# A graph layer's gather stage on runs of 128 rows with tables of their own, in place of runs of 256

## The chip, the cores and the metric

The kernel runs on one core of one Trainium2 chip. The metric is the device time of one execution, in microseconds (us). Engines are named as in the profile: PE is TensorE's matmul, PEld its weight load, DVE is VectorE, ACT is ScalarE, POOL is GpSimd, and SP is SyncE, which here only issues transfers.

## The reference

There are 6250 nodes with 128 features and 206250 edges, sorted by `dst`, each with 20 attributes and a weight. Two graph layers run one after the other:

```python
# first layer: a filter per edge, summed by src
Wij = (ssp(f_ij @ W_f1 + b_f1) @ W_f2 + b_f2) * edge_weight[:, None]
agg = segment_sum(h[dst] * Wij, src)                 # h = x @ W_in2f
x = layernorm(x + ssp(agg @ W_o1 + b_o1) @ W_o2 + b_o2)
# second layer: a softmax of the edge weights over each node's edges, summed by dst
ew = exp(edge_weight - segment_max(edge_weight, dst)[dst])
alpha = ew / segment_sum(ew, dst)[dst]
agg = segment_sum(alpha[:, None] * x[src], dst)
comb = normalize(0.5 * (x @ W_self + b_self + normalize(agg) @ W_nb + b_nb))
x = layernorm(x + layernorm(comb) * gamma + beta)
```

## The kernel before

Nodes are cut into 49 blocks of 128. The edge rows, sorted by `dst`, lie in DRAM as `meta_by_dst`: weight, source, destination and place, 16 bytes a row, 206848 rows of which the last 598 are padding whose source is the padding node 6272. A *window* is a run of rows that belongs to one block of destinations; it starts at the block's first row plus a multiple of its length, so only a block's last window reaches over into rows that belong to another block, and these drop out. The number of windows is fixed when the kernel is built, at a bound that holds for any data: 854 windows of 256 rows (`NW2`). Those beyond the last real one are clamped to the last rows of the array, all padding, and marked with a node number that matches nothing. Counted from the inputs, 831 windows of 256 rows are real here, and 1639 of 128 rows.

The stages come one after the other:

- **prologue** (about 0 to 110 us): `window_tables` (L121 to L153) works out each window's first row, its block's column in the sums and its first node, on DVE; they go through DRAM into `regs_dst` (read into registers by `load_rows`, L749) and, broadcast over the partitions, into `first_dst`.
- **messages** (to about 2330 us): 427 steps of four times 128 rows; PE, ACT and DVE make the messages, POOL scatters 128 rows an instruction to DRAM (L1383). Beside it, hand-placed work runs at certain *bodies* of 8 steps: `at10` and `at14` are such places.
- **sum_messages** (to about 2560 us): loads message runs of 512 rows and sums them by `src`; it also loads `x_nodes`.
- **first_layer_out** (to about 2670 us).
- **attention**, the gather stage (to about 4854 us): the subject of the change.
- **second_layer_out**: the rest.

In attention a step is W = 2 windows of 256 rows, held as four tiles of 128 rows (K = 2 tiles a window), and there are N = 427 steps, unrolled by BODY = 8. Each engine runs its own loop over the steps, with its stages at fixed lags. In iteration m:

- SP `load` (L1649): two loads of `meta` for step m, up to eight steps ahead.
- DVE `maxima` (m-2), `classify` (m), `add` (m-6): `maxima` reduces each window's masked weights to a maximum per node (L1708), keeps a running maximum per block by a scan over the windows (L1713) and takes the drop since the window before (L1715, L1716); `classify` makes the integer source indices (L1695) and the mask of the rows that are not a node's (L1701); `add` scales the block's sums by exp(drop) and adds the window's product from PSUM (L1725), one instruction a window, at a column from a register.
- POOL `gather` (m): four indirect DMAs of 128 rows of 512 bytes from `x1_dram` into one of eight `xg` buffers (L1673). It waits for the indices of step m and for the `total` of step m-8.
- PE `transposes` (m-4, L1754), `weights` (m-1, L1745 and L1746), `total` (m-5, L1764): the product of the transposed exponentials with the gathered rows. The two tiles of a window accumulate in PSUM, both windows in one bank, and the bank alternates from step to step.
- ACT `exponentials` (m-3): one Exp of 128x256 a window (L1799) and one of 128x2 for the drops (L1800); `evacuate` (m-4): one 128x512 copy (L1806).

Of the kernel before, what the change touches and what calls it, by code (L numbers as in the profile page):

```python
# [5 lines left out]
ALU = mybir.AluOpType  # L6
# [45 lines left out]
Q2 = -(-NW2 // P)  # L52
QS = 2
# [155 lines left out]
def prologue(nc, t, a):  # L209

    with ExitStack() as ctx:
# [24 lines left out]
        in_row, n_ge, start_col, start_row = sb("in_row", [NBLK, 4]), sb("n_ge", [NBLK, 2]), sb("start_col_dst", [NBLK, 1]), sb("start_row", [P, NBLK + 1])  # L236
# [34 lines left out]
        def _(sp):  # L271
# [34 lines left out]
            for k in range(2):  # L306
                sp.dma_start(t.regs_dst[0:1, k, :], t.ints_dram_dst[2 * k:2 * k + 1, :]).then_inc(loaded["tables"], 16)
# [441 lines left out]
def load_rows(nc, sp, tab, row, first, n, most):  # L749

    _, values = nc.values_load_multi_w_load_instructions(tab[0:1, row, bass.ds(first, n)], engines=[sp.engine], min_val=0,
                                                         max_val=most, skip_runtime_bounds_check_because=ROWS_OK)
    return values
# [167 lines left out]
def messages(nc, t):  # L921

    with ExitStack() as ctx:
# [31 lines left out]
        tiles = table_tiles(sb, QS, "src")  # L955

# [13 lines left out]
        def _(sp):  # L970
# [28 lines left out]
            def load_tables(q):  # L999
# [3 lines left out]
                for k in range(2):  # L1003
                    sp.dma_start(t.regs_src[0:1, k, units], t.ints_dram_src[q, k:k + 1, 0:n]).then_inc(tables_in, 16)
# [18 lines left out]
            def at14():  # L1023
                sp.wait_ge(tables_in, 96)
                after_scatter(0)
# [25 lines left out]
            for i in range(BODIES * BODY, N):  # L1051
                step(i // BODY * BODY, i % BODY, N, [(0, load)])

        @block.vector
        def _(dve):
# [114 lines left out]
            def at10():  # L1170
                v.memset(t.sums[:, :], 0.0).then_inc(cleared, 1)
                dve.wait_ge(cleared, 1)

# [203 lines left out]
        def _(pool):  # L1377
# [6 lines left out]

            steps(pool, N, (0, scatter))
# [4 lines left out]
def sum_messages(nc, t, x_in):  # L1390

    with ExitStack() as ctx:
# [7 lines left out]
        def _(sp):  # L1400
# [7 lines left out]
            sp.dma_start(t.regs_dst[0:1, 1, :], t.ints_dram_dst[1:2, :]).then_inc(dst_loaded, 16)  # L1408
# [4 lines left out]
            sp.wait_ge(dst_loaded, 16)  # L1413
# [190 lines left out]
def attention(nc, t):  # L1604
# [4 lines left out]
    with ExitStack() as ctx:  # L1609
# [9 lines left out]
        W, K = STEP // 2, 2  # L1619
        N = NW2 // W  # L1620
# [8 lines left out]
        new, diff, shrink = ([sb(f"{x}{u}", [P, W]) for u in range(BODY)] for x in ("new_max", "diff", "shrink"))  # L1629
        fresh = sb("fresh", [P, P * Q2])  # L1630
# [6 lines left out]
        def has_batch(j, u):  # L1637
# [4 lines left out]
        (source_ok, local_ok, other_ok, w_made, top_ok, below_ok, new_ok, diff_ok, ew_ok, ewT_made, ewT_ok, sum_made, sum_added,  # L1642
         start_ok) = (sem(x) for x in ("source_ok", "local_l1_ok", "other_ok", "w_made", "top_ok", "minus_top_ok", "new_ok", "diff_ok", "ew_ok",
# [4 lines left out]
        def _(sp):  # L1648
            def load(j, u):  # L1649
                i = j + u  # L1650
                wait(sp, w_made, i - BODY + 1)
                rows = load_rows(nc, sp, t.regs_dst, 0, W * i, W, ET - G2)
                for w in range(W):
                    sp.dma_start(meta[u][:, K * w:K * w + K, :].rearrange("p k d -> p (k d)"),
                                 t.meta_by_dst[bass.ds(rows[w], G2), :].rearrange("(p k) d -> p (k d)", p=P)).then_inc(loaded[u], 16)
# [4 lines left out]
        def _(pool):  # L1660
# [4 lines left out]
            def gather(j, u):  # L1665
# [3 lines left out]
                if not isinstance(j, int) or i >= BODY:  # L1669
                    pool.wait_ge(sum_made, i - BODY + 1)  # L1670
# [9 lines left out]
        def _(dve):  # L1680
# [3 lines left out]
            chain.then(v.memset(new[BODY - 1][:, :], NONE))  # L1684

            chain.then(v.memset(fresh[:, 0:1], 1.0))
            chain.then(v.tensor_tensor(fresh[:, 1:], t.first_dst[:, 1:], t.first_dst[:, 0:P * Q2 - 1], ALU.not_equal))
            chain.then(v.tensor_scalar(fresh[:, :], fresh[:, :], 2 * NONE, -NONE, ALU.mult, ALU.add))

            def classify(j, u):  # L1690
# [5 lines left out]
                v.tensor_tensor(local[b][:, :].rearrange("p (w k) -> p w k", w=W), meta[u][:, :, 2].rearrange("p (w k) -> p w k", w=W),  # L1696
                                t.first_dst[:, bass.ds(W * i, W)][:, :, None].to_broadcast([P, W, K]), ALU.subtract).then_inc(local_ok, 1)
# [6 lines left out]
            def maxima(j, u):  # L1704
# [7 lines left out]
                before = new[(u - 1) % BODY][:, W - 1:W]  # L1712
                v.tensor_tensor_scan(new[u][:, :], fresh[:, bass.ds(W * i, W)], below[u][:, :], before, ALU.max, ALU.min).then_inc(new_ok, 1)  # L1713
                dve.wait_ge(new_ok, i + 1)
                v.tensor_scalar(diff[u][:, 0:1], new[u][:, 0:1], before, 0.0, ALU.subtract, ALU.min)  # L1715
                v.tensor_scalar(diff[u][:, 1:2], new[u][:, 1:2], new[u][:, 0:1], 0.0, ALU.subtract, ALU.min).then_inc(diff_ok, 1)  # L1716

            def add(j, u):
                i, b = j + u, u % 2
                at = load_rows(nc, dve, t.regs_dst, 1, W * i, W, (NBLK - 1) * MSG)  # L1720
                dve.wait_ge(sum_made, i + 1)
                for w in range(W):
                    wait(dve, sum_added, i * W + w)
                    sums = t.sums[:, bass.ds(at[w], MSG)]
                    v.scalar_tensor_tensor(sums, sums, shrink[u][:, w:w + 1], ps_sum[b][:, w * 256:w * 256 + MSG], ALU.mult, ALU.add).then_inc(sum_added, 1)  # L1725
# [11 lines left out]
        def _(pe):  # L1737
# [19 lines left out]
            def total(j, u):  # L1757
# [3 lines left out]
                wait(pe, sum_added, W * (i - 1))  # L1761
                for k in range(STEP):
                    at = k // K * 256
                    last = nc.tensor.matmul(ps_sum[b][:, at:at + MSG], share[b][:, k, :], xg[u][:, k, :], start=(k % K == 0), stop=(k % K == K - 1))  # L1764
                last.then_inc(sum_made, 1)
# [23 lines left out]
        def _(act):  # L1789
# [3 lines left out]
            def exponentials(j, u):  # L1793
                i, b = j + u, u % 2
                act.wait_ge(diff_ok, i + 1)
                wait(act, ewT_made, i - 1)
                for w in range(W):
                    cols = slice(w * K * P, (w + 1) * K * P)
                    s.activation(grown[b][:, cols], ps_w[b][:, cols], ACT.Exp, bias=new[u][:, w:w + 1])  # L1799
# [261 lines left out]
```

## Time and profile before

| | us |
|---|---|
| median of 3 runs (lowest, highest) | 4962.13 (4950.53, 4973.18) |
| the profiled execution's own time | 4960.44 |
| its span, first to last instruction | 4958.8 |
| attention, first gather to last | 2681.8 to 4828.3 |
| busy: PE, PEld, DVE, ACT, POOL | 3934, 3500, 3366, 2397, 3340 |
| granted TensorE clock, mean | 0.88 |

The trace holds every instruction with its start and duration. "Idle before" is the time in which an engine did nothing ahead of an instruction, and the releaser is what ended it. "issue" means that the engine waited for nothing that the profile shows. A matmul on float32 operands appears as two MATMUL records, so a step's four matmuls of L1764 are eight records.

### The profile page before, as it was taken

How to read it: one execution, taken by the hardware profiler on the slowest of the kernel's cores; microseconds unless marked ns; L12 is line 12 of the kernel's file. 1: busy time of each engine (PE TensorE's matmuls, PEld its weight loads, DVE VectorE, ACT ScalarE, POOL GpSimd, SP SyncE). 2: the span in 40 equal slices, each digit the busy share in tenths (PEclk: the TensorE clock that was granted, in tenths of full speed). 3: DMA queues.
4: the chain of work that ended last, by engine and by line, in shares of the span. 5: the costliest groups of instructions: out<-in, count | busy, mean ns of one | idle time of the engine just before them, and what ended most of it. 6: DMA issues, size and time to landing. Idle time of an engine off the chain costs nothing. (4 is left out here: it accounts for less than half of the span.)

```text
span 4958.8 us, 126155 instructions
## 1 busy us (share of the span) xinstructions
PE 3934.3 (79%) x31076; PEld 3499.8 (71%) x31105; DVE 3366.0 (68%) x14150; ACT 2396.9 (48%) x5836; POOL 3339.9 (67%) x3494
## 2 busy tenths in 40 slices
PE   5888889997799999995897777777777777777762
PEld 3776679986688888885776666666666666666652
DVE  4777778875688888774876666666666665656647
ACT  5776767775577777773453222222222222222221
POOL 3677777777777777775002777777777777777771
PEclk8999999998899999997996888888888888888875
DMA  7223245542455555553741222222222222222252
GB/s 219 58 62 73 62 118 140 143 110 68 123 143 143 143 143 143 141 140 104 245 145 48 54 54 54 54 54 54 54 54 54 54 54 54 54 54 54 54 47 32
DMA packets 715184, 453.00 MB, mean 91 GB/s; under 512 B 546214, under 2 KB 579145, under 8 KB 714780
## 3 DMA queue, kind: packets, MB, share of 16 engines
q1 hardware_dynamic: 605404, 210.14, 19.6%
q0 software_dynamic: 109664, 241.51, 17.4%
q8 instruction: 48, 0.79, 0.1%
q14 instruction: 68, 0.56, 0.0%
HBM read 326.90 MB, written 140.88 MB: 94 GB/s over the span
## 5 line engine op out<-in xcount | busy, mean ns | idle before, releaser
L1383 POOL DMA_INDIRECT messages<-msg,place x1708 | 1659.8, 972 | 563.2 <-issue 508.8
L1673 POOL DMA_INDIRECT xg<-x_nodes,source x1708 | 1627.2, 953 | 530.2 <-issue 512.4
L1764 PE MATMUL ps_l<-xg,ewT 128*128 128x129 f32 x3416 | 598.2, 328 | 583.2 <-DMA xg<-x_nodes,source 552.8
L1806 ACT COPY ewT<-ps_ewT 128x512 f32<-128x512 f32 x427 | 249.9, 585 | 1542.8 <-PE ps_ewT L1754 1540.8
L1764 PEld LDWEIGHTS ps_l<-xg,ewT 128*128 128x128 f32 x3416 | 501.5, 225 | 686.2 <-issue 686.1
L1745 PE MATMUL ps_w<-ident,meta_l 128*128 128x128 f32 x3416 | 756.7, 350 | 8.8 <-DVE other L1701 8.8
L1745 PEld LDWEIGHTS ps_w<-ident,meta_l 128*128 128x128 f32 x3416 | 667.9, 243 | 47.9 <-DVE other L1701 9.2
L1246 PE MATMUL ps_filter<-weights,soft 128*128 128x128 f32 x3416 | 509.4, 294 | 130.0 <-DVE soft L1094 127.4
L1246 PEld LDWEIGHTS ps_filter<-weights,soft 128*128 128x128 f32 x3416 | 426.0, 196 | 240.8 <-DVE soft L1094 186.6
L1708 DVE TENSOR_REDUCE top<-ps_w 128x2 f32<-128x512 f32 x427 | 294.5, 690 | 417.1 <-PE ps_w L1746 412.7
L1101 DVE SCALAR_TENSOR_TENSOR msg<-ps_filter,meta_ring,hdst 128x128 f32<-128x128 f32 x1708 | 479.5, 343 | 143.3 <-PE ps_filter L1246 137.2
L1725 DVE SCALAR_TENSOR_TENSOR sums<-sums,shrink,ps_l 128x129 f32 x854 | 298.3, 349 | 349.4 <-PE ps_l L1764 257.9
L1227 PE MATMUL ps_pre<-filtT,w 128*128 128x128 f32 x3416 | 492.9, 290 | 0.0
L1227 PEld LDWEIGHTS ps_pre<-filtT,w 128*128 128x128 f32 x3416 | 433.3, 199 | 0.0
L1746 PE MATMUL ps_w<-minus_big,other 128*128 128x128 bf16 x1708 | 422.3, 247 | 0.0
L917 PE MATMUL ps_sum_early<-msg_in_early,member_src_early 128*128 128x128 f32 x3360 | 420.6, 279 | 0.0
L917 PEld LDWEIGHTS ps_sum_early<-msg_in_early,member_src_early 128*128 128x128 f32 x3360 | 396.5, 193 | 5.0 <-issue 1.8
L1235 PE MATMUL ps_hdst<-h,memberT 128*128 x5124 | 365.3, 223 | 0.0
L1799 ACT ACTIVATE ew<-ps_w,new_max 128x256 f32<-128x256 f32 x854 | 360.5, 478 | 0.1
L1329 ACT COPY filtT<-ps_T 128x128 f32<-128x128 f32 x427 | 113.2, 265 | 508.0 <-PE ps_T L1218 478.4
L1754 PE MATMUL ps_ewT<-ident,ew 128*128 128x128 f32 x1708 | 345.8, 340 | 0.0
L1701 DVE TENSOR_SCALAR other<-ids,local_l 128x128 bf16<-128x128 bf16 x1708 | 334.8, 276 | 15.2
(324 smaller groups left out, 6751.7 us busy)
## 6 DMA issues: line engine op xcount, KB each, us to landing
msg_in_early<-messages SPq DMA_DIRECT2D x420, 258.0 KB
msg_in_late<-messages SPq DMA_DIRECT2D x192, 258.0 KB, 2.8
messages<-msg,place POOLq DMA_INDIRECT x1708
xg<-x_nodes,source POOLq DMA_INDIRECT x1708
f_ones<-filters_by_dst SPq DMA_DIRECT2D x854, 20.0 KB
meta_ring<-meta_by_dst SPq DMA_DIRECT2D x854, 4.0 KB
meta_l<-meta_by_dst SPq DMA_DIRECT2D x854, 4.0 KB
filters_by_dst<-in_edge_attr POOLq DMA_DIRECT2D x1, 4640.0 KB, 55.4
```

Source lines behind the costliest of these rows:

```text
L917: last = nc.tensor.matmul(z.ps[x % 2][:, d * P:d * P + D], z.member[x % 2][:, d, c, :], z.msg[x % z.ring][:, d, c, 0:D], start=(c == 0), s ...
L1101: last = v.scalar_tensor_tensor(msg[:, u, k, 0:D], ps_filter[:, k, :], meta[:, u, k, 0:1], hdst[b][:, k, :], ALU.mult, ALU.mult)
L1227: last = nc.tensor.matmul(ps_pre[b][:, k, :], t.w1[:, k, :], filtT[b][:, :], start=True, stop=True)
L1235: last = nc.tensor.matmul(ps_hdst[:, k, :], memberT[b][:, k, :], table[:, bass.ds(blocks[u][k // K] + part * D, D)], start=(part == 0), st ...
L1246: last = nc.tensor.matmul(ps_filter[:, k, :], act1[b][:, k * P:(k + 1) * P], t.weights[:, 1, :], start=False, stop=True, skip_group_check= ...
L1383: pool.indirect_dma_start(t.messages, bass.IndirectOffsetOnAxis(ap=place[:, u, k:k + 1], axis=0), msg[:, u, k, :], None).then_inc(scattere ...
L1673: pool.indirect_dma_start(xg[u][:, k, 0:D], None, t.x1_dram, bass.IndirectOffsetOnAxis(ap=source[u][:, k:k + 1], axis=0)).then_inc(gathere ...
L1745: nc.tensor.matmul(to, meta[u][:, k, 0:1].to_broadcast([P, P]), t.ident[:, :], start=True, stop=False, skip_group_check=True)
L1746: last = nc.tensor.matmul(to, other[b][:, k, :], t.minus_big[:, :], start=False, stop=True, skip_group_check=True)
L1754: last = nc.tensor.transpose(ps_ewT[b][:, k * P:(k + 1) * P], grown[b][:, k * P:(k + 1) * P], t.ident[:, :])
L1764: last = nc.tensor.matmul(ps_sum[b][:, at:at + MSG], share[b][:, k, :], xg[u][:, k, :], start=(k % K == 0), stop=(k % K == K - 1))
L1799: s.activation(grown[b][:, cols], ps_w[b][:, cols], ACT.Exp, bias=new[u][:, w:w + 1])
```

## The change

Attention works on windows of 128 rows: W = STEP = 4 windows a step, one tile each, `NW1` = 1660 windows and N = 415 steps. The windows get tables of their own (`ints_fine`, `nodes_fine`; `Q1` = 13 windows a partition in place of 7): `window_tables` is called a third time at `at10` of messages, SP stores the tables at `at14`, and sum_messages loads them into `regs_fine` and `first_fine` where it loaded one row of `regs_dst` before. In each step there are four loads of `meta` of 128 rows in place of two of 256, four adds in place of two, four Exp of 128x128 in place of two of 128x256, a Relu ahead of the last Exp, and one or two subtractions in place of two. The four products no longer accumulate: each goes to its own half bank, the two banks are both used in every step, and `total` waits for the step before's adds of the same bank. The tables that registers are read from now have their two rows in two partitions. The first layer's own windows stay at 256 rows.

```diff
+NW1 = windows(P, STEP)
+Q1 = -(-NW1 // P)
...
+        fine_tiles = (tiles[0], [sb(f"{x}_fine", [P, Q1]) for x in ("wb", "bc", "pad", "s", "s2")],
+                      [m[:, :, :, :].rearrange("p d c e -> p (d c e)")[:, 0:Q1 * NBLK].rearrange("p (q b) -> p q b", b=NBLK) for m in z.member])
...
             def at14():
+                sp.wait_ge(fine_ok, 1)
+                for k in range(2):
+                    sp.dma_start(t.ints_dram_fine[k, :].rearrange("(p q) -> p q", p=P), fine_ints[:, k, :]).then_inc(fine_stored, 16)
+                sp.dma_start(t.nodes_dram_fine.rearrange("(p q) -> p q", p=P), fine_nodes[:, :]).then_inc(fine_stored, 16)
                 sp.wait_ge(tables_in, 96)
...
             def at10():
                 v.memset(t.sums[:, :], 0.0).then_inc(cleared, 1)
                 dve.wait_ge(cleared, 1)
+                dve.wait_ge(fine_numbered, 1)
+                window_tables(nc, chain, fine_tiles, t, t.start_dst, P, Q1, 0, ET - P, fine_ids, fine_ints, fine_nodes)
+                v.memset(t.dve_junk[:, 0:1], 0.0).then_inc(fine_ok, 1)
...
+            nc.gpsimd.iota(fine_ids[:, :], pattern=[[1, Q1]], base=0, channel_multiplier=Q1, allow_small_or_imprecise_dtypes=True).then_inc(fine_numbered, 1)
             steps(pool, N, (0, scatter))
...
-            sp.dma_start(t.regs_dst[0:1, 1, :], t.ints_dram_dst[1:2, :]).then_inc(dst_loaded, 16)
+            for k in range(2):
+                sp.dma_start(t.regs_fine[k:k + 1, :], t.ints_dram_fine[k:k + 1, :]).then_inc(dst_loaded, 16)
+            sp.dma_start(t.first_fine[:, :], t.nodes_dram_fine[None, :].to_broadcast([P, P * Q1])).then_inc(dst_loaded, 16)
...
-        W, K = STEP // 2, 2
-        N = NW2 // W
+        W = STEP
+        N = NW1 // W
...
-                rows = load_rows(nc, sp, t.regs_dst, 0, W * i, W, ET - G2)
+                rows = load_rows(nc, sp, t.regs_fine, 0, W * i, W, ET - P)
                 for w in range(W):
-                    sp.dma_start(meta[u][:, K * w:K * w + K, :].rearrange("p k d -> p (k d)"),
-                                 t.meta_by_dst[bass.ds(rows[w], G2), :].rearrange("(p k) d -> p (k d)", p=P)).then_inc(loaded[u], 16)
+                    sp.dma_start(meta[u][:, w, :], t.meta_by_dst[bass.ds(rows[w], P), :]).then_inc(loaded[u], 16)
...
-                    pool.wait_ge(sum_made, i - BODY + 1)
+                    pool.wait_ge(sum_made, 2 * i - (2 * BODY - 2))
...
-            chain.then(v.tensor_tensor(fresh[:, 1:], t.first_dst[:, 1:], t.first_dst[:, 0:P * Q2 - 1], ALU.not_equal))
+            chain.then(v.tensor_tensor(fresh[:, 1:], t.first_fine[:, 1:], t.first_fine[:, 0:P * Q1 - 1], ALU.not_equal))
...
-                v.tensor_scalar(diff[u][:, 0:1], new[u][:, 0:1], before, 0.0, ALU.subtract, ALU.min)
-                v.tensor_scalar(diff[u][:, 1:2], new[u][:, 1:2], new[u][:, 0:1], 0.0, ALU.subtract, ALU.min).then_inc(diff_ok, 1)
+                if u == 0:
+                    v.tensor_tensor(diff[u][:, 0:1], before, new[:, at:at + 1], ALU.subtract)
+                    v.tensor_tensor(diff[u][:, 1:W], new[:, at:at + W - 1], new[:, at + 1:at + W], ALU.subtract).then_inc(diff_ok, 1)
+                else:
+                    v.tensor_tensor(diff[u][:, :], new[:, at - 1:at + W - 1], new[:, at:at + W], ALU.subtract).then_inc(diff_ok, 1)
...
-                at = load_rows(nc, dve, t.regs_dst, 1, W * i, W, (NBLK - 1) * MSG)
-                dve.wait_ge(sum_made, i + 1)
+                at = load_rows(nc, dve, t.regs_fine, 1, W * i, W, (NBLK - 1) * MSG)
                 for w in range(W):
+                    half, col = w // 2, w % 2 * 256
+                    if w % 2 == 0:
+                        dve.wait_ge(sum_made, 2 * i + (half + 1))
                     wait(dve, sum_added, i * W + w)
                     sums = t.sums[:, bass.ds(at[w], MSG)]
-                    v.scalar_tensor_tensor(sums, sums, shrink[u][:, w:w + 1], ps_sum[b][:, w * 256:w * 256 + MSG], ALU.mult, ALU.add).then_inc(sum_added, 1)
+                    v.scalar_tensor_tensor(sums, sums, shrink[u][:, w:w + 1], ps_sum[half][:, col:col + MSG], ALU.mult, ALU.add).then_inc(sum_added, 1)
...
-                wait(pe, sum_added, W * (i - 1))
                 for k in range(STEP):
-                    at = k // K * 256
-                    last = nc.tensor.matmul(ps_sum[b][:, at:at + MSG], share[b][:, k, :], xg[u][:, k, :], start=(k % K == 0), stop=(k % K == K - 1))
-                last.then_inc(sum_made, 1)
+                    half, col = k // 2, k % 2 * 256
+                    if k % 2 == 0:
+                        wait(pe, sum_added, W * (i - 1) + 2 * (half + 1))
+                    last = nc.tensor.matmul(ps_sum[half][:, col:col + MSG], share[b][:, k, :], xg[u][:, k, :], start=True, stop=True)
+                    if k % 2 == 1:
+                        last.then_inc(sum_made, 1)
...
+                s.activation(lost[u][:, :], diff[u][:, :], ACT.Relu).then_inc(lost_ok, 1)
                 for w in range(W):
-                    cols = slice(w * K * P, (w + 1) * K * P)
-                    s.activation(grown[b][:, cols], ps_w[b][:, cols], ACT.Exp, bias=new[u][:, w:w + 1])
-                s.activation(shrink[u][:, :], diff[u][:, :], ACT.Exp).then_inc(ew_ok, 1)
+                    cols, at = slice(w * P, (w + 1) * P), 1 + W * u + w
+                    s.activation(grown[b][:, cols], ps_w[b][:, cols], ACT.Exp, bias=new[:, at:at + 1])
+                act.wait_ge(lost_ok, i + 1)
+                s.activation(shrink[u][:, :], lost[u][:, :], ACT.Exp, scale=-1.0).then_inc(ew_ok, 1)
...
-        t.regs_src, t.regs_dst = sb("regs_src", [1, 2, NSUM], I32), sb("regs_dst", [1, 2, P * Q2], I32)
+        t.regs_src, t.regs_dst = sb("regs_src", [2, NSUM], I32), sb("regs_dst", [2, P * Q2], I32)
```

## Rows read from the trace of the kernel before

**Rows 1.** Busy time by stretch (engines, granted clock, DMA share, GB/s).

```profile
2350.00:2370.00 20.00, 10.72 (x71) 10.28 (x70) 8.15 (x40) 4.65 (x17) 0.00 (x0) 0.74 0.98 288
...
2800.00:4740.00 1940.00, 1422.34 (x9260) 1292.50 (x9258) 1175.18 (x5020) 547.16 (x1544) 1469.83 (x1543) 0.82 0.23 54
...
4780.00:4800.00 20.00, 11.55 (x72) 10.24 (x72) 9.08 (x39) 4.10 (x12) 15.12 (x17) 0.83 0.93 40
```

**Rows 2.** The gathers L1673: durations in ns, starts, what ended the idle time before.

```profile
L1673 POOL DMA_INDIRECT xg<-x_nodes,source x1708: 947/952/1085, 2681.8 to 4828.3; - x190
  issue: 512.4, 1681
  DVE source L1695: 17.8, 27
```

**Rows 3.** Who waited for whom, 2900 to 4800 us (total us, times, longest).

```profile
PE ps_l L1764 <- DMA xg<-x_nodes,source: 511.3, 377, 4.0
...
DVE sums L1725 <- PE ps_l L1764: 208.5, 190, 2.7
```

**Rows 4.** Timeline of DVE over one step without a wait.

```profile
3504.32 0.16 DVE L1695 CAST source<-meta_l 128x4 int32<-128x4 f32 x1
...
3505.67 0.83 DVE L1725 SCALAR_TENSOR_TENSOR sums<-sums,shrink,ps_l 128x129 f32 x2 [0.32 <-issue]
...
3507.72 0.21 DVE L1715 TENSOR_SCALAR diff<-new_max 128x1 f32<-128x1 f32 x1
3507.85 0.20 DVE L1716 TENSOR_SCALAR diff<-new_max 128x1 f32<-128x1 f32 x1
3507.97 0.16 DVE L1695 CAST source<-meta_l 128x4 int32<-128x4 f32 x1
```

**Rows 5.** Timeline of PE, L1764 at the stage's end.

```profile
4770.79 1.56 PE L1764 MATMUL ps_l<-xg,ewT 128*128 128x129 f32 x8 [2.06 <-DMA xg<-x_nodes,source]
...
4777.03 1.16 PE L1764 MATMUL ps_l<-xg,ewT 128*128 128x129 f32 x8 [1.73 <-DMA xg<-x_nodes,source]
...
4850.55 2.06 PE L1764 MATMUL ps_l<-xg,ewT 128*128 128x129 f32 x8 [4.76 <-issue]
```

**Rows 6.** SP's DMA queue, 2900 to 4700 us (packets, MB, share).

```profile
q1 hardware_dynamic: 102868, 2.97, 3.0%
```

**Rows 7.** Timeline of the stage's start.

```profile
2679.00 1.09 DVE L1687 TENSOR_TENSOR fresh<-first_dst 128x895 f32<-128x895 f32 x1
2680.13 0.63 DVE L1688 TENSOR_SCALAR fresh<-fresh 128x896 f32<-128x896 f32 x1
...
2681.81 1.01 POOL L1673 DMA_INDIRECT xg<-x_nodes,source  x1 [9.88 <-DVE source L1695]
```

**Rows 8.** The page: scatters, attention's Exp, a 128x128 copy on ACT.

```profile
L1383 POOL DMA_INDIRECT messages<-msg,place x1708 | 1659.8, 972 | 563.2 <-issue 508.8
...
L1799 ACT ACTIVATE ew<-ps_w,new_max 128x256 f32<-128x256 f32 x854 | 360.5, 478 | 0.1
L1329 ACT COPY filtT<-ps_T 128x128 f32<-128x128 f32 x427 | 113.2, 265 | 508.0 <-PE ps_T L1218 478.4
```

**Rows 9.** First and last of the dst tables in the prologue (timeline, DVE).

```profile
44.13 0.21 DVE L127 TENSOR_TENSOR n_dst<-start_row 128x49 f32<-128x49 f32 x1
...
50.93 0.38 DVE L153 TENSOR_SCALAR window_ints_dst<-bc_dst 128x7 int32<-128x7 f32 x2
```

**Rows 10.** Message tiles made on DVE (L1101) up to two moments.

```profile
100.00:480.00 380.00, 81.09 (x288) 0.93 0.30 62
100.00:520.00 420.00, 88.96 (x316) 0.93 0.29 62
```

**Rows 11.** Scatters issued on POOL (L1383) up to the same moments.

```profile
100.00:480.00 380.00, 257.59 (x266) 0.93 0.30 62
100.00:520.00 420.00, 288.08 (x298) 0.93 0.29 62
```

**Rows 12.** The waits at the start of sum_messages.

```profile
DVE local_src_late L873 <- DMA msg_in_late<-messages: 9.1, 1, 9.1
```

## What I predict, before any run of the changed kernel

> **What bounds the kernel now.** The table of busy shares doesn't single out an engine, so I read by stage. Attention is the stage that the change rewrites. In 1940 us of it PE is busy 1422, DVE 1175, ACT 547 and POOL 1470 us [rows 1]: nobody is full. Look next at what each engine's idle time ended in. POOL's is "issue" in 1681 of 1708 cases, 0.30 us each; 27 ended with the indices that DVE makes, and none with a buffer coming free [rows 2]. The others wait: PE waits for gathered rows in practically every step, and DVE waits for PE's product in half of them [rows 3]. So the stage runs at POOL's pace, one gather after another. Its pitch is (4828.3 - 2681.8) / 1707 = 1.2575 us, of which 0.952 is the instruction and 0.30 the gap [rows 2]. A step of four takes 5.03 us.
>
> The end of the stage is different, and this is easy to miss. Up to 4770.79 the totals of PE come at POOL's pace; from 4777.03 on they come 11 steps in 73.5 us, 6.68 us a step or 1.671 a gather [rows 5], while POOL goes on at 1.2575. The DMA engines are 93% busy there for 40 GB/s, against 23% for 54 GB/s before [rows 1]. That is where the real windows end: 831 windows are 1662 gathers, and gather 1662 is due at 2681.8 + 1662 x 1.2575 = 4771.8. All the gathers behind it (2 x 23 = 46) read one and the same row, the padding node's, 128 times each. My reading is that the repeated row makes the transfer itself slow, so that this tail runs at 1.671 us a gather and not at POOL's pitch. As a check, 2681.8 + 1662 x 1.2575 + 46 x 1.671 = 4848.7, and the last total starts at 4850.55 [rows 5]; the 1.9 us between are the landing. POOL has then been done for over 20 us.
>
> **The change, part by part.**
>
> *Gathers.* 1660 windows make 1660 gathers in place of 1708. 1639 are real (23 fewer: less is read over at the blocks' ends) and 21 are padding (25 fewer). If pitch and tail rate stay, the stage shortens by 23 x 1.2575 + 25 x 1.671 = 28.9 + 41.8 = 70.7 us. By the count alone, at POOL's pitch, it would be 48 x 1.2575 = 60.4; the other 10.3 is tail that no longer builds up.
>
> *DVE in each step.* In a step in which it waits for nothing, DVE takes 3507.97 - 3504.32 = 3.65 us from one L1695 to the next [rows 4]. Added: two adds at 0.83 / 2 = 0.415 each with their waits, 0.83. Two registers more to read: I bound them by nothing and by the 0.32 us gap that stands ahead of the adds now [rows 4], and take half, 0.16. Removed: one of the two subtractions, 0.13 by their starts [rows 4]. That makes 4.51 us (4.35 to 4.67) against 5.03 available. So DVE goes under POOL's pace, with 0.5 us a step of room; it had 1.4.
>
> *PE and the banks.* The number of matmuls in a step is the same, 3.69 us busy a step by rows 1 (1422.34 over 385.8 steps). The new wait is that `total` of step i needs the adds of step i-1, where it needed those of i-2. Behind it on PE's queue are the transposes and the masked weights of the next step, on which DVE's maxima wait. But the adds follow the product within DVE's own iteration, 0.83 us a bank, and the next product isn't due before its gathers land, 5.03 us later. Cost nothing, hidden by the wait for the gathered rows [rows 3]. Were that cover gone, it would be up to 1.7 us a step.
>
> *ACT.* 547.16 / 385.8 = 1.42 us a step. Two Exp at 0.478 become four, each between 0.265 (a 128x128 copy) and 0.478 [rows 8], plus a Relu of about 0.2: 1.7 to 2.6 us a step, of 5.03. Nothing.
>
> *SP and its queue.* Four loads of 128 pieces of 16 bytes in place of two of 128 pieces of 32: pieces double, bytes halve. The queue takes 3.0% of the DMA engines now [rows 6]; by pieces it would be 6%, beside 23% in all [rows 1]. Issued up to eight steps ahead. Nothing.
>
> *POOL.* Its wait for a free buffer has another register expression and no other instruction. Eight buffers are kept, and PE is less than a step behind. Nothing; the iota ahead of the scatters is done while the first messages are made.
>
> *Start of the stage, on the path.* The first gather waits for DVE, which first makes `fresh` over 896 windows, 1.09 + 0.63 us [rows 7]. Over 1664 it is 1.86 times as much, +1.48 at most; I take +1.4.
>
> *Tables in messages.* The dst tables took 50.93 + 0.38 - 44.13 = 7.2 us on DVE for 7 windows a partition [rows 9]. For 13 it is at most 13 / 7 of that, 13.4 us, and about 10.4 if only the wide instructions grow. They come at `at10`, right behind the clear of the sums that is there now. What hides them is DVE's lead: at 480 us DVE has made 288 / 4 = 72 steps and POOL has scattered 266 / 4 = 66.5, so 5.5 steps of 5.05 us, 28 us [rows 10, 11]. The clear lies between the two moments and costs one step of the lead (79 against 74.5 at 520 us). 4.5 steps, 23 us, carry another 13. Nothing; without the lead it is up to 13 us. The three stores at `at14` are issued by SP, which runs eight steps ahead: nothing.
>
> *Loads in sum_messages.* `first_fine` is 128 x 1664 x 4 bytes = 852 KB, put ahead of the message loads. There the DMA engines are 98% busy at 288 GB/s [rows 1], and DVE already waits 9.1 us for its first message behind `x_nodes` [rows 12]. So it comes on top: 852 / 288 = 3.0 us. The ends are 0, if the later rounds win it back, and 6, if a broadcast that reads 6.6 KB for all partitions is half as fast.
>
> Sum: -70.7 + 1.4 + 3.0 = -66.3 us. On the profiled execution's own 4960.4 that gives 4894.1; the median of the runs is 1.7 above it: **4896 us**.
>
> **Rivals.**
>
> *A. DVE, or its hand-over with PE, becomes the bound.* For it: the room shrinks to 0.5 us a step, and my 4.51 has no waits on other engines in it. Against: DVE and PE run several steps ahead of what a gather needs. It decides from 5.03 us a step; 66.3 / 415 = 0.16 us more, 5.19 us a step, eats the whole gain, and at 5.3 the time is 4896 + 415 x 0.27 = 5008, slower than before.
>
> *B. The gathers get a longer pitch* with more transfers and more DVE work beside them. The scatters of messages, with four SP loads a step beside them, take 0.972 where a gather takes 0.952, with the same gap [rows 2, 8]. At their pace the stage is 1660 x 0.020 = 33 us longer: 4929.
>
> *C. The engines lock each other out.* The gathers vary from 0.947 to 1.085 us and their median is 0.952, although DVE is busy 61% of the time [rows 1, 2]; so the DVE work of today doesn't stretch them. If the two added sums held POOL up for their full length, 415 x 0.70 = 290 us, the time would be about 5186. The Trainium skill ("SBUF — State Buffer", Who interferes with whom) says that a DVE instruction in a 2-port performance mode shuts GpSimd out of a port pair that it needs to write its descriptors, and that one with at most one SBUF input outside these modes doesn't. The sums read one operand from PSUM, so by that rule they are harmless, which agrees with the rows; their new neighbours of one to four elements are too short to matter either way.
>
> *D. The tail isn't the repeated row*, but belongs to the end of the stage as such, and keeps its 20 us. Then only the count counts: 60.4 - 4.4 = 56 us, 4906. Against it: the DMA share jumps where gather 1662 is due.
>
> *E. The change gives nothing,* because something other than the gathers' number sets the stage: 4962 + 4. Rows 2 leave little for it.
>
> **How the numbers follow.** The forecast 0.75, A 0.07 (half of it slower than before, as much of the rest lost in between), B 0.08, C 0.02, D 0.06, E 0.02. From the forecast itself: the loads 3 us less or 3 more, the register reads nothing, the medians of a few runs about 7 to either side: 4884 to 4908. The range reaches over D and B: 4882 to 4930, and leaves out A, C, E and the far ends of the forecast, some 0.15. A change within 0.5% (25 us) is about what a measurement of this kernel can't tell from none. Faster by more than that, below 4937: the forecast, B, D and a little of A, 0.90. Same: a part of A and E, 0.05. Slower: C and the half of A, 0.05.
>
> **What the changed profile would show.** 1660 gathers at 0.95 us with gaps of 0.30 "issue"; a share of POOL in attention as now; DVE up from 3.05 to about 3.5 us busy a step. The DMA share jumps once about 1639 gathers are out, and the last total starts some 11 us behind the last gather in place of 22. First gather 1.4 us later behind the stage's start. The wait of the first message in sum_messages 12 us in place of 9. No new wait of POOL for messages around 520 us. Wrong would be: gaps of POOL that end with `source` or a total (A), gathers of 0.97 and more (B, C), a tail of 20 us (D).

## The result, and the profile after

| | before | after |
|---|---|---|
| median, us (lowest, highest; 4 runs each) | 4966.98 (4950.53, 4973.18) | 4897.61 (4888.5, 4905.6) |
| ratio, 95% interval | | 0.9874 (0.985 to 0.9898) |
| the profiled execution's span | 4958.8 | 4904.0 |

The change is 1.3% faster by the ratio: 63 us, or 69 by the medians, 4897.6 where 4896 was forecast. The profiled executions differ by only 55 us. Stages that the change doesn't touch vary by more than that gap: the one ahead of attention takes between 92 and 112 us from one profiled execution to the next. So from here on I compare stages, each from its own start.

The gathers after, to be held against [rows 2]. Columns: durations in ns (least, median, most), first and last start, then what ended the idle time before, total and times.

```profile
L1690 POOL DMA_INDIRECT xg<-x_nodes,source x1660: 947/952/1022, 2692.8 to 4780.0; - x185
...
  issue: 503.2, 1651
  DVE source L1712: 13.2, 8
  PE ps_l L1787: 0.3, 1
```

There are 1660 in place of 1708, still 0.952 us each and one behind the other: (4780.0 - 2692.8) / 1659 = 1.2581 us, where it was 1.2575. Nothing but "issue" ends their gaps. From first to last start they take 2087.2 us in place of 2146.5.

The stage's end on PE, against [rows 5], and DVE's first instruction behind it:

```profile
4752.52 1.13 PE L1787 MATMUL ps_l<-xg,ewT 128*128 128x129 f32 x8 [0.71 <-issue]
4758.85 2.06 PE L1787 MATMUL ps_l<-xg,ewT 128*128 128x129 f32 x8 [3.49 <-issue]
...
4792.10 2.06 PE L1787 MATMUL ps_l<-xg,ewT 128*128 128x129 f32 x8 [4.62 <-DMA xg<-x_nodes,source]
```

```profile
4798.90 10.15 DVE L1884 BATCH_NORM_STATS2 stats<-sums 128x6 f32<-128x128 f32 x52 [3.60 <-PEq L1626]
```

The totals come every 5 us up to 4752.52; then the last five steps take 4792.10 - 4758.85 = 33.3 us, 6.65 a step. The last total starts 12.1 us behind the last gather's start, where it was 4850.55 - 4828.35 = 22.2. The idle 3.60 us in the last line were 0.47 before:

```profile
4854.04 10.16 DVE L1858 BATCH_NORM_STATS2 stats<-sums 128x6 f32<-128x128 f32 x52 [0.47 <-PEq L1609]
```

One step of DVE without a wait, against [rows 4]:

```profile
3505.33 0.17 DVE L1712 CAST source<-meta_l 128x4 int32<-128x4 f32 x1
...
3506.52 1.79 DVE L1747 SCALAR_TENSOR_TENSOR sums<-sums,shrink,ps_l 128x129 f32 x4
3508.22 0.68 DVE L1724 TENSOR_REDUCE top<-ps_w 128x4 f32<-128x512 f32 x1
...
3509.51 0.16 DVE L1736 TENSOR_TENSOR diff<-new_max 128x4 f32<-128x4 f32 x1
3509.70 0.17 DVE L1712 CAST source<-meta_l 128x4 int32<-128x4 f32 x1
```

It takes 4.37 us in place of 3.65. The four adds in it take 1.79 us, and one of them takes 0.35, so they start (1.79 - 0.35) / 3 = 0.48 us apart. The idle time ahead of the first is 0.12 us, where it was 0.32 [rows 4]. The start of the stage, against [rows 7]; SP's queue, against [rows 6]; and DVE's wait at the start of sum_messages, against [rows 12]:

```profile
2688.79 1.89 DVE L1704 TENSOR_TENSOR fresh<-first_fine 128x1663 f32<-128x1663 f32 x1
2690.72 1.03 DVE L1705 TENSOR_SCALAR fresh<-fresh 128x1664 f32<-128x1664 f32 x1
```

```profile
q1 hardware_dynamic: 206208, 3.02, 5.9%
```

```profile
2366.74 0.17 DVE L875 TENSOR_TENSOR local_src_late<-msg_in_late,first_src 128x8 f32<-128x8 f32 x1 [11.05 <-DMA msg_in_late<-messages]
```

The tables are made on DVE from 507.79 to 515.7. Message tiles made (L1112) and scattered (L1397) up to 520 and 600 us, against [rows 10, 11]:

```profile
100.00:520.00 420.00, 86.69 (x308) 0.92 0.29 61
100.00:600.00 500.00, 106.97 (x380) 0.93 0.29 62
```

```profile
100.00:520.00 420.00, 287.12 (x297) 0.92 0.29 61
100.00:600.00 500.00, 347.90 (x360) 0.93 0.29 62
```

DVE's lead falls to (308 - 297) / 4 = 2.75 steps and is 5 again at 600 us. From 500 to 600 us POOL never waited longer than its usual 0.3 us for it.

### The profile page after: what moved, and what is told of

Read it like the earlier page. It is cut to its first block and busy times, and to the rows that moved or that the text cites. A ratio compares the mean times of both kernels' runs of the same rounds, so it can differ in the third digit from the quotient of the medians.

```text
span 4904.0 us, 131841 instructions
## 1 busy us (share of the span) xinstructions
PE 3882.2 (79%) x30816; PEld 3447.7 (70%) x30817; DVE 3580.8 (73%) x14481; ACT 2544.5 (52%) x7033; POOL 3295.4 (67%) x3447
## 5 line engine op out<-in xcount | busy, mean ns | idle before, releaser
L1397 POOL DMA_INDIRECT messages<-msg,place x1708 | 1659.8, 972 | 552.8 <-issue 508.7
L1690 POOL DMA_INDIRECT xg<-x_nodes,source x1660 | 1582.5, 953 | 516.8 <-issue 503.2
L1787 PE MATMUL ps_l<-xg,ewT 128*128 128x129 f32 x3320 | 578.1, 325 | 565.4 <-DMA xg<-x_nodes,source 534.7
L1787 PEld LDWEIGHTS ps_l<-xg,ewT 128*128 128x128 f32 x3320 | 482.1, 222 | 668.4 <-issue 557.8
L1747 DVE SCALAR_TENSOR_TENSOR sums<-sums,shrink,ps_l 128x129 f32 x1660 | 579.4, 349 | 235.4 <-PE ps_l L1787 35.8
L1767 PE MATMUL ps_w<-ident,meta_l 128*128 128x128 f32 x3320 | 732.7, 349 | 10.0 <-DVE other L1717 10.0
L1767 PEld LDWEIGHTS ps_w<-ident,meta_l 128*128 128x128 f32 x3320 | 646.1, 242 | 47.7 <-DVE other L1717 10.4
L1112 DVE SCALAR_TENSOR_TENSOR msg<-ps_filter,meta_ring,hdst 128x128 f32<-128x128 f32 x1708 | 479.7, 344 | 156.8 <-PE ps_filter L1260 147.5
L1724 DVE TENSOR_REDUCE top<-ps_w 128x4 f32<-128x512 f32 x415 | 285.6, 688 | 253.1 <-PE ps_w L1768 250.4
L1824 ACT ACTIVATE ew<-ps_w,new_max 128x128 f32<-128x128 f32 x1660 | 470.1, 372 | 0.0
L1768 PE MATMUL ps_w<-minus_big,other 128*128 128x128 bf16 x1660 | 408.8, 246 | 0.0
L1249 PEld LDWEIGHTS ps_hdst<-h,memberT 128*128 128x128 bf16 x5124 | 330.0, 99 | 6.9 <-issue 1.0
```

The source lines that it names most:

```text
L1112: last = v.scalar_tensor_tensor(msg[:, u, k, 0:D], ps_filter[:, k, :], meta[:, u, k, 0:1], hdst[b][:, k, :], ALU.mult, ALU.mult)
L1249: last = nc.tensor.matmul(ps_hdst[:, k, :], memberT[b][:, k, :], table[:, bass.ds(blocks[u][k // K] + part * D, D)], start=(part == 0), st ...
L1397: pool.indirect_dma_start(t.messages, bass.IndirectOffsetOnAxis(ap=place[:, u, k:k + 1], axis=0), msg[:, u, k, :], None).then_inc(scattere ...
L1690: pool.indirect_dma_start(xg[u][:, k, 0:D], None, t.x1_dram, bass.IndirectOffsetOnAxis(ap=source[u][:, k:k + 1], axis=0)).then_inc(gathere ...
L1767: nc.tensor.matmul(to, meta[u][:, k, 0:1].to_broadcast([P, P]), t.ident[:, :], start=True, stop=False, skip_group_check=True)
L1768: last = nc.tensor.matmul(to, other[b][:, k, :], t.minus_big[:, :], start=False, stop=True, skip_group_check=True)
```

## The experiments

For each run I give the median, that of the kernel before on the same chip, and the ratio with its interval; and, because it doesn't carry the other stages' scatter, the length of attention in the profile, from the first gather to the first statistics behind the stage: 2172.2 us before, 2106.1 after.

**What the tail is.** The padding windows are clamped to other rows, in the changed kernel (here) and in the kernel before:

```diff
+    if back:
+        chain.then(v.tensor_scalar(bc[:, :], wb[:, :], NBLK - 0.5, -float(back), ALU.is_gt, ALU.mult))
+        chain.then(v.tensor_tensor(s[:, :], s[:, :], bc[:, :], ALU.add))
...
-                window_tables(nc, chain, fine_tiles, t, t.start_dst, P, Q1, 0, ET - P, fine_ids, fine_ints, fine_nodes)
+                window_tables(nc, chain, fine_tiles, t, t.start_dst, P, Q1, 0, ET - P, fine_ids, fine_ints, fine_nodes, back=3072)
```

> The changed kernel, with one difference: the 21 windows behind the last real one are clamped 3072 rows further up, so that their gathers read 128 different nodes each; their marks still make them drop out of the sums. If the slow tail comes from the one repeated row, these gathers land at POOL's pitch of 1.258 us, the DMA share stays near 0.25 to the end, the last total starts about 2 us behind the last gather's start in place of 12, and the kernel is 21 x 0.41 = 9 us faster than the changed one, near 4889 where before is 4967. If the tail belongs to the end of the stage, it stays at 12 us and the time at 4898.

> The kernel before, with its 23 padding windows clamped 3072 rows further up in the same way. Repeated row: the last total starts about 2 us behind the last gather in place of 22, and the kernel is 46 x 0.41 = 19 to 20 us faster than before, near 4947. End of the stage: no change, 4967.

The first: 4889.82 against 4961.83, 0.9852 (0.9821 to 0.9882); attention 2097.7 us. The second: 4942.67 against 4961.83, 0.9961 (0.9939 to 0.9982); attention 2152.5 us. So attention is 8.4 and 19.7 us shorter, as forecast. The tail is gone: the last total and the last gather of the first,

```profile
4777.85 2.06 PE L1790 MATMUL ps_l<-xg,ewT 128*128 128x129 f32 x8 [4.47 <-DMA xg<-x_nodes,source]
```

```profile
4774.67 0.95 POOL L1693 DMA_INDIRECT xg<-x_nodes,source  x1 [0.30 <-issue]
```

are 3.2 us apart in place of 12.1, and 2.6 in place of 22.2 in the second. The DMA share where the tail was, 4740 to 4760 us in the first and 4790 to 4820 in the second (columns as in [rows 1]), is 0.21 and 0.20:

```profile
4740.00:4760.00 20.00, 12.98 (x84) 11.47 (x84) 12.67 (x46) 7.08 (x29) 15.13 (x17) 0.83 0.21 51
```

```profile
4790.00:4820.00 30.00, 18.05 (x108) 15.85 (x108) 9.98 (x37) 6.84 (x18) 22.82 (x24) 0.77 0.20 54
```

Beside two small instructions on DVE in the tables, only the rows that the padding gathers read differ. The slow tail is the repeated row.

**The count alone.** The kernel before leaves out 11 steps that hold padding alone, which these inputs allow; and the changed kernel gets as many gathers as before:

```diff
-        N = NW2 // W
+        N = 832 // W
```

```diff
-NW1 = windows(P, STEP)
+NW1 = 1708
```

> The kernel before with 256-row windows, but attention ends after 416 of its 427 steps (832 windows, of which 831 are real for these inputs; only padding is left out). Nothing else of the change is in it. If the number of gathers and what they read set the stage, 44 padding gathers less are worth 44 x 1.671 = 73.5 us: 4893, slightly below the changed kernel. If the change owes its gain to something else, such as products that don't accumulate or the bank order, this stays well above: by POOL's pitch alone it would be 44 x 1.2575 = 55 us, 4912, and by no effect of the count 4967.

> The changed kernel with 1708 windows of 128 rows in place of 1660: as many gathers as the kernel before, 69 of them padding. If the count and the tail are all, it costs 48 x 1.671 = 80 us: 4978, about 10 us slower than before, and the buffers may run out in the tail, so that POOL waits for a total there. If windows of 128 rows are better in themselves, it stays below 4967.

The first: 4886.4 against 4961.83, 0.9846 (0.9816 to 0.9876), 75 us less with nothing of the change in it. The second: 4981.12, 1.0043 (1.0025 to 1.006), slower than before. Its attention takes 2186.6 us, 80.5 more than with 1660 windows, where 80 was forecast. The change's structure (four products, four adds, two banks a step) is worth nothing in itself; its gain is the count and the tail. (That attention is 14.4 us longer than in the kernel before, with as many gathers, is the longer tail: 36.3 us in place of 22.2.) The profile of the last shows a tail of 36 us, since 69 gathers stand in it, at 0.93 of the DMA engines:

```profile
4760.00:4800.00 40.00, 23.19 (x135) 21.06 (x134) 20.85 (x80) 10.88 (x42) 30.25 (x33) 0.74 0.93 39
```

**DVE's room, first try.** One and two instructions more in each step:

```diff
+                for x in range(1):
+                    v.tensor_tensor(junk[:, x, :], t.x_nodes[:, 0:3, :].rearrange("p b d -> p (b d)"), t.x_nodes[:, 3:6, :].rearrange("p b d -> p (b d)"), ALU.add)
```

> The changed kernel with one more instruction on DVE in every step, behind the adds: a sum of two 128x384 float32 tiles into a tile that nobody reads, some 0.45 us. By the prediction DVE needs 4.5 of the 5.03 us of a step, so this just fits: DVE busy about 4.0 us a step, the gathers keep their pitch of 1.258 us, and the time stays at 4898 with before at 4965, or is at most 20 us longer. If DVE is already at its limit in the changed kernel (rival A), the step grows by the full 0.45 us, 415 x 0.45 = 187 us: 5085.

> As the run before it with two such instructions, some 0.9 us a step. DVE then needs about 5.4 us, 0.4 over a step of gathers: POOL waits for the indices that DVE makes, and the time is 415 x 0.4 = 160 us longer, 5060 (4990 to 5150). If there is more room than predicted, as the small number of DVE's waits would deny, it stays at 4898.

With one: 4937.57 against 4959.97, 0.9946 (0.9926 to 0.9965), outside what was expected. With two: 5003.07, 1.0086 (1.0057 to 1.0116), inside its 4990 to 5150. Against the changed kernel that is 40 and 106 us. With one, DVE was not full: it still waits for PE (90 us of 1500), and POOL's gaps before the gathers add up to 516.7 us, in the changed kernel 516.8; what grew are the gathers themselves:

```profile
L1691 POOL DMA_INDIRECT xg<-x_nodes,source x1660 | 1625.6, 979 | 516.7 <-issue 500.2
```

0.979 us in the mean in place of 0.953, times 1660 is 43 us, the whole loss. The timeline shows where:

```profile
3503.80 0.55 DVE L1750 TENSOR_TENSOR junk<-x_nodes 128x384 f32<-128x384 f32 x1
3503.98 1.20 POOL L1691 DMA_INDIRECT xg<-x_nodes,source  x1 [0.30 <-issue]
3505.49 0.95 POOL L1691 DMA_INDIRECT xg<-x_nodes,source  x1 [0.30 <-issue]
```

The gather that starts under the sum takes 1.20 us, the next 0.95. That is rival C, with another instruction than the change adds.

With two, the gathers take 1.016 us in the mean, which is 105 us again, but this run is no proof that they are the cause. DVE waits for next to nothing there (12 of 1500 us), PE waits for DVE's adds in place of gathered rows, and in nearly every step the profile names DVE's indices as what released a gather, though with no longer gap (3000 to 4500 us):

```profile
PE ps_l L1790 <- DVE sums L1748: 411.8, 519, 2.0
POOL xg L1691 <- DVE source L1713: 86.3, 283, 0.3
```

DVE's own step, from one L1713 to the next, is 5.23 us at the least and 5.29 in the median. That alone is 415 x (5.29 - 5.03) = 108 us, so a full DVE accounts for the loss as well as the longer gathers do, and the run can't tell one from the other. The expectations further down that read this run as "not because DVE was full" say more than it shows.

**DVE's room, without that.** The added work is now of the kind of the change's own adds, one operand in PSUM, two, four or six a step; and one instruction with a single operand in SBUF.

```diff
+                    if w in (0, 2):
+                        nodes = t.x_nodes[:, 2 * w:2 * w + 2, :].rearrange("p b d -> p (b d)")[:, 0:MSG]
+                        v.scalar_tensor_tensor(junk[:, w, :], nodes, shrink[u][:, w:w + 1], ps_sum[half][:, col:col + MSG], ALU.mult, ALU.add)
```

> The changed kernel with two more instructions a step on DVE of the very kind of the added ones (scalar_tensor_tensor, 128x129, one operand in SBUF and one in PSUM), with a result that nobody reads: some 0.75 us. The two runs with sums of two SBUF tiles were slower because a gather that starts under such a sum takes up to 1.34 us in place of 0.95, on average 0.979 and 1.016, and not because DVE was full. If that goes with the two operands in SBUF, the gathers keep 0.953 us here. DVE took 4.2 us for a step without a wait in those runs (less the added sum), so with 0.75 more it needs about 4.9 of 5.03: time 4898 (before 4962), at most 20 more. If any DVE work stretches the gathers, they rise to 0.99 or more and the time by 60 us. If the prediction's 4.5 us was right, DVE needs 5.25 and the time rises by 90.

> As the run before it with four such instructions a step, some 1.5 us. DVE then needs 5.6 to 5.7 us a step and is the bound: POOL's idle time before a gather grows beyond 0.30 and ends with the indices from DVE, the gathers still take 0.953 us, and the time is 415 x 0.6 = 250 us longer, 5150. This is the point from which rival A decides.

> The changed kernel with six more such instructions a step on DVE in place of four. With four, DVE had no idle step left and its step was 5.04 us, as long as four gathers. Two more that nothing hides are about 0.3 us each: DVE's step becomes 5.6 us, POOL's gathers keep 0.953 us, but the gap ahead of one in four grows beyond 0.30 us and ends with the indices of DVE. The time is 415 x 0.6 = 250 us longer, 5145 (5080 to 5200). If it stays at 4895, DVE isn't what would bind and rival A was priced wrongly.

> The changed kernel with one float32 tensor_scalar of 128x768 a step on DVE, SBUF to SBUF, one tensor operand, some 0.45 us, in the place where the sum of two SBUF tiles was. If the stretching needs two operands in SBUF, the gathers keep 0.953 us and the time 4898. If an SBUF to SBUF instruction of the fast kind holds POOL up for its length where a gather's start falls under it, one gather in four is longer by up to 0.4 us, the mean 0.98 to 1.05, and the time 40 to 160 us longer.

| | median | before there | ratio (interval) | gather, ns |
|---|---|---|---|---|
| two more | 4901.85 | 4960.95 | 0.9879 (0.9842 to 0.9916) | 953 |
| four more | 4892.49 | 4960.95 | 0.986 (0.9819 to 0.9902) | 955 |
| six more | 5230.31 | 4968.17 | 1.0528 (1.0478 to 1.0577) | 951 |
| one scalar op | 4890.59 | 4960.95 | 0.9856 (0.9821 to 0.9892) | 954 |

Beside such adds the gathers keep their length (the longest is 1.01 us), so adds of this kind don't touch them. My forecast for four was wrong by 250 us, and the timeline shows why. Chained adds start 0.48 us apart, of which 0.35 is the add itself; an extra one between two of them falls mostly into the gap and moves the next to 0.64. So four cost 4 x 0.16 = 0.64 us and not 1.5. DVE's step becomes 5.04 us and still goes into 5.03:

```profile
3501.30 0.17 DVE L1713 CAST source<-meta_l 128x4 int32<-128x4 f32 x1
...
3506.34 0.17 DVE L1713 CAST source<-meta_l 128x4 int32<-128x4 f32 x1
```

PE then waits for DVE's adds, where it waited for gathered rows [rows 3], and POOL doesn't notice (3000 to 4500 us):

```profile
PE ps_l L1791 <- DVE sums L1751: 388.2, 476, 1.6
POOL xg L1691 <- issue: 363.5, 1192, 0.3
```

With six, DVE needs 5.48 us without a wait and the edge is passed. At 5230 the time is above the 5080 to 5200 that were expected. POOL waits for the indices:

```profile
POOL xg L1691 <- issue: 286.4, 837, 1.7
POOL xg L1691 <- DVE source L1713: 245.9, 182, 3.8
```

A step takes (5108.1 - 2685.6) / 1659 x 4 = 5.84 us. That is 0.36 over DVE's own 5.48; the waits of DVE for PE that came with it, up to 3.2 us, were not taken apart. So the room that the change leaves is 5.03 - 4.37 = 0.66 us a step, and rival A is steep from there.

The instruction with a single operand needs a closer look than its mean gives. Its durations (least, median, most), then one from the start of the stage and one from its middle, each with the gather beside it:

```profile
L1750 DVE TENSOR_SCALAR junk<-x_nodes x415: 551/769/808, 2696.9 to 4783.1; 128x768 f32<-128x768 f32 x139
```

```profile
2696.94 0.55 DVE L1750 TENSOR_SCALAR junk<-x_nodes 128x768 f32<-128x768 f32 x1
2697.20 1.12 POOL L1691 DMA_INDIRECT xg<-x_nodes,source  x1 [0.30 <-issue]
...
3501.51 0.95 POOL L1691 DMA_INDIRECT xg<-x_nodes,source  x1 [0.30 <-issue]
3502.05 0.80 DVE L1750 TENSOR_SCALAR junk<-x_nodes 128x768 f32<-128x768 f32 x1
```

By itself it takes 0.55 us for 768 elements, as long as the sum above takes for 384. When it starts first, the gather that starts under it grows, up to 1.335 us. When it starts between 0.5 and 0.78 us into a gather, as in most steps, it ends 1.33 us after that gather's start whenever it began, and so it is the one that grows, to 0.61 to 0.81 us, while the gather keeps 0.95. The two hold each other up in either order. The time doesn't show it, because in this kernel DVE mostly comes second and has the room. So a second operand in SBUF isn't needed to lengthen a gather.

**The table loads, and a better version.** The three loads of the tables go behind the message loads; then they and the node loads are spread between the rounds, together with the other padding rows.

```diff
-            for k in range(2):
-                sp.dma_start(t.regs_fine[k:k + 1, :], t.ints_dram_fine[k:k + 1, :]).then_inc(dst_loaded, 16)
-            sp.dma_start(t.first_fine[:, :], t.nodes_dram_fine[None, :].to_broadcast([P, P * Q1])).then_inc(dst_loaded, 16)
             with sp.Fori(1, ROUNDS) as k:
                 for x in range(PAIRS):
                     pair_step(k, x, N, (0, load))
+            for k in range(2):
+                sp.dma_start(t.regs_fine[k:k + 1, :], t.ints_dram_fine[k:k + 1, :]).then_inc(dst_loaded, 16)
+            sp.dma_start(t.first_fine[:, :], t.nodes_dram_fine[None, :].to_broadcast([P, P * Q1])).then_inc(dst_loaded, 16)
```

```diff
+            cuts = (1, 3, 6, 9, 12, ROUNDS)
+            for c in range(5):
+                with sp.Fori(cuts[c], cuts[c + 1]) as k:
+                    for x in range(PAIRS):
+                        pair_step(k, x, N, (0, load))
+                if c < 4:
+                    node_load(c)
+                if c == 3:
...
```

> The changed kernel with the three loads of the new tables issued behind all message loads of sum_messages in place of ahead of them. DVE's wait for its first message behind the node loads goes back from 11 to 13 us to about 9, as in the kernels with the old tables, and the stage, from SP's first message load to PE's first product of the next stage, from 232 to about 230 us. In the time that is 2 us and not to be told from none. If the wait stays at 11 or more, the tables weren't what lengthened it.

> The version that the runs point to: the changed kernel with its padding windows clamped 3072 rows further up (9 us by the run on that), and with the four node loads and the three table loads of sum_messages spread between the rounds of message loads in place of ahead of them. DMA is 78% busy in that stage and PE 92%, so the wait of 11 to 13 us at its start goes, and what comes back later is little: the stage takes 222 us in place of 232. Together 4898 - 9 - 10 = 4879, where before is 4965. If the loads only move the wait, it stays near 4889.

The first: 4891.23 against 4959.97, 0.9861 (0.9832 to 0.989). DVE's wait behind the node loads is back at 8.97 us:

```profile
2363.90 0.17 DVE L875 TENSOR_TENSOR local_src_late<-msg_in_late,first_src 128x8 f32<-128x8 f32 x1 [8.97 <-DMA msg_in_late<-messages]
```

From SP's first message load to PE's first product of the next stage it takes 230.4 us, as in the three kernels with the old tables (230.1, 230.2, 230.3); the changed kernel and the two with tables ahead of the loads take 231.8, 232.2 and 232.5. So the tables cost about 2.0 us in that stage. The second spreads them too: the stage takes 219.1 us, 12.7 less than in the changed kernel, and the wait behind the node loads is gone. Its median is 4885.25 against 4959.97, 0.9845 (0.9823 to 0.9867), the fastest of the full versions by its ratio; that is 75 us less than before, where 86 less was expected. Against the kernel that changes only the padding rows (0.9852) the intervals overlap, so of the stage's 13 us the medians show some 4, and even these within their scatter. It is valid for any input, as the changed kernel is.

**The scatter between executions.** The stage between sum_messages and attention, whose code is the same in all: the changed kernel (112 us), the kernel before (108) and the one with 416 steps (92). The columns are those of [rows 1]; the sixth number behind the length is the granted clock as a share of 2.4 GHz.

```profile
2570.00:2682.00 112.00, 88.05 (x287) 57.45 (x286) 48.50 (x136) 41.91 (x72) 0.33 (x8) 0.63 0.11 31
```

```profile
2564.00:2672.00 108.00, 84.26 (x287) 55.01 (x287) 48.65 (x137) 41.97 (x72) 0.33 (x8) 0.65 0.11 32
```

```profile
2571.00:2663.00 92.00, 69.06 (x285) 45.97 (x283) 48.38 (x136) 41.63 (x72) 0.33 (x8) 0.77 0.13 38
```

The work is the same and the stage is shorter the higher the clock: 20 us of an execution's time are decided there. Between the profiles before and after it is 4 of the 14 us by which their 55 falls short of the medians' 69; sum_messages began 3.7 us later in the one after. This is why 2 us are read from a stage and not from the time.

## Why the prediction was right, point by point

- **The bound.** Right. POOL's pitch is unchanged to 0.05%, and work on DVE beside it that fills its step changes nothing.
- **Gathers and tail, -70.7.** The gathers' part is -59.3 (forecast -60.4; 48 fewer, and a pitch longer by 0.0006 us makes 1.0 of it). The tail's part is -10.1 (forecast -10.3). The reading that the repeated row makes it was shown by the first pair of experiments; rival D falls.
- **DVE, 4.51 us a step.** Measured 4.37, inside 4.35 to 4.67, but by two errors that offset each other. I took half of the 0.83 us that two adds span as the price of one; they start 0.48 apart, so two more cost 0.96. The registers, for which I added 0.16, cost nothing: the idle time ahead of the adds fell by 0.20. DVE is busy 3.6 us a step, where about 3.5 was said. Rival A was right in direction: the run with two sums of SBUF tiles (0.26 us over the pace, 106 us) fits its price, and six adds (0.45 over, 333 us) cost more than 415 x 0.45 = 187. Its edge lies at four more adds.
- **PE and the banks, nothing.** Right: PE's weight loads wait for DVE's adds at times (68 us of 1500), and the products still wait for gathered rows.
- **ACT.** 539.88 us of 1500, 1.81 a step, inside 1.7 to 2.6. **SP:** 5.9% of the DMA engines, forecast 6.
- **Start, +1.4.** Measured 1.89 + 1.03 - 1.72 = +1.2.
- **Tables in messages, nothing.** 7.9 us, below my 10.4 to 13.4, because the two instructions that took 0.81 and 1.35 us in the prologue (L139, L141), from which I scaled, take 0.82 each here, although they are wider. They came out of DVE's lead, as said.
- **Loads, +3.0.** Measured +2.0. The size was off, not the mechanism.
- **Not foreseen: +3.1** between the last add and the next stage (3.60 in place of 0.47). It is there in the kernels of 415 and 416 steps (3.60, 3.61, 4.01) and not in those of 427 (0.47, 0.47, 0.32), whatever their windows are. But the number of steps isn't all: with 415 steps and adds put on DVE it is 3.28 (two), 2.96 (four) and 0.32 (six). Its cause stays open.
- **Sum.** -59.3 - 10.1 + 1.2 + 2.0 + 3.1 = -63.1, forecast -66.3; by the ratio -63, with an interval of -51 to -75, and by the medians -69.4. The errors of the small terms are below what the time can show. That the median lies within 2 us of the forecast is luck; the two big terms, gathers and tail, are not.
- **Rivals B and C.** The gathers took 0.953 in the mean, so neither came. C exists for instructions that the change doesn't add: the sum with two operands in SBUF, and the wide one with a single operand in SBUF, which takes 768 elements in the time of the sum's 384. The added adds, with one operand in PSUM, leave the gathers alone. The Trainium skill ("SBUF — State Buffer", Who interferes with whom) says that an instruction with both inputs in SBUF contends with GpSimd's reads; the lengthened gathers agree with it. The remark in the same section of the Trainium skill that a `tensor_tensor` didn't stall a DMA does not fit these gathers, which it lengthened by up to 0.39 us.

## What to carry to other kernels

When one queue's instructions follow each other without a gap, count them and price the count; what the other engines do is free up to their edge, as long as none of their instructions holds up the queue's own, so work out where that edge is and look at the queue's longest instructions, not only at their mean. Look at the padding at a stage's end apart: gathers that all read one row can be slower than the queue that issues them, and giving them other rows to read costs two small instructions. Compare stages from their own start before trusting a small difference of the whole.

## What the runs showed of the hardware

- An indirect DMA of 128 rows of 512 bytes from one and the same row lands every 1.67 us (1.74 in the run with 69 of them), with the DMA engines 93% busy; from 128 different rows it keeps up with 1.258 us at 23%.
- An instruction of VectorE with two float32 operands in SBUF (128x384, 0.55 us) lengthens a gather that starts under it from 0.95 to 1.20 us here, 1.34 at most.
- One with a single operand in SBUF and its result there (128x768) takes 0.55 us when it starts first, and the gather that starts under it takes up to 1.335. Started 0.5 to 0.78 us into a gather, it ends 1.33 us after the gather's start, 0.61 to 0.81 us long, and the gather keeps 0.95.
- One with an operand in PSUM (128x129) leaves the gathers' mean within 2 ns, up to four a step.
- Chained adds leave room for others: two that wait for each other start 0.48 us apart, and with an independent 0.35 us add between them 0.64, so that one costs 0.16 us.
